# Attention and mixture-of-experts layer: the shared expert by quarters ahead of the routed loop, the bias product inside attention's last units, router logits with the weights stationary

**Trace summary.** One profiled execution on the slowest core, in us unless ns is written; L12 is line 12 of the kernel. 1 busy time (PEld: TensorE's weight loads), 2 busy tenths in 40 slices (PEclk: granted clock), 3 DMA queues, 4 the chain that ended last, 5 costly groups with the idle time before them and its releaser, 6 DMA issues. The chain is left out here.

```text
span 640.3 us, 12373 instructions
## 1 busy us (share of the span) xinstructions
PE 580.2 (91%) x3649; PEld 511.9 (80%) x3650; DVE 522.8 (82%) x1488; ACT 463.6 (72%) x1182; POOL 380.2 (59%) x483
## 2 busy tenths in 40 slices
PE   2779999999999999999999998779989887899983
PEld 2668899999999999999999996667878775688863
DVE  4978998988888988888988889449888876577756
ACT  2659788888888888888888888465666765255550
POOL 5856768856668766677766657165755447044430
PEclk9898999999999999999999999889898969999997
DMA  8863676666866668666666679577658654123317
GB/s 288 230 156 88 180 175 165 148 165 168 210 159 152 164 163 207 161 160 165 165 163 160 153 169 276 165 256 251 214 154 245 88 204 152 59 84 99 98 62 253
DMA packets 59649, 108.44 MB, mean 169 GB/s; under 512 B 10025, under 2 KB 32607, under 8 KB 59327
## 3 DMA queue, kind: packets, MB, share of 16 engines
q1 hardware_dynamic: 57711, 102.53, 59.8%
q0 software_dynamic: 1872, 5.12, 2.3%
HBM read 38.63 MB, written 18.66 MB: 89 GB/s over the span
## 5 line engine op out<-in xcount | busy, mean ns | idle before, releaser
L406 POOL TENSOR_TENSOR sc<-sc,rc 128x128 f32<-128x128 f32 (+3 forms) x256 | 176.3, 720 | 112.6 <-DVE rc L805 112.6
L644 ACT ACTIVATE sc<-sc,nm 128x128 f32<-128x128 f32 (+3 forms) x256 | 140.5, 552 | 0.0
L785 DVE CUSTOM_DVE_ANT_0 sc<-sps,madd 128x512 f32<-128x512 f32 (+3 forms) x256 | 119.5, 486 | 23.4 <-PE sps L522 21.5
L811 DVE TENSOR_TENSOR pl<-tps,ph 128x512 fp32r<-128x512 f32 (+1 forms) x192 | 111.3, 593 | 14.0 <-ACT ph L655 13.7
L522 PE MATMUL sps<-kk,qq 128*128 128x128 f32 (+3 forms) x512 | 106.4, 331 | 2.2 <-DVE mx L785 2.2
L655 ACT ACTIVATE ph<-tps 128x512 fp32r<-128x512 f32 (+1 forms) x192 | 96.4, 520 | 16.1 <-PE tps L537 15.3
L537 PE MATMUL tps<-ident,sc 128*128 128x128 f32 x640 | 94.4, 277 | 7.6 <-DVE pl L811 5.0
L522 PEld LDWEIGHTS sps<-kk,qq 128*128 128x128 f32 x512 | 81.8, 193 | 10.8 <-DVE mx L785 2.8
L537 PEld LDWEIGHTS tps<-ident,sc 128*128 128x128 f32 x640 | 74.4, 142 | 16.1 <-DVE pl L811 6.9
L550 PE MATMUL zps<-ph,vv 128*128 128x512 f32 (+3 forms) x256 | 79.6, 322 | 1.3 <-DVE pl L811 1.3
L550 PE MATMUL zps<-pl,vv 128*128 128x512 f32 (+3 forms) x256 | 73.8, 325 | 0.0
(11 more groups left out here) (194 smaller groups left out, 1388.4 us busy)
## 6 DMA issues: line engine op xcount, KB each, us to landing
kk<-kqt SPq DMA_DIRECT2D x128, 256.0 KB, 4.4
qq<-kqt SPq DMA_DIRECT2D x128, 128.0 KB, 2.4
ww<-in_w SPq DMA_DIRECT2D x18, 512.0 KB, 4.3
zt<-zz SPq DMA_DIRECT2D x32, 256.0 KB, 2.9
zs<-zt SPq DMA_DIRECT2D x8, 1024.0 KB, 6.3
s<-scales SPq DMA_DIRECT2D x1, 3456.0 KB
hb<-rows_in SPq DMA_DIRECT2D x23, 128.5 KB
rows_in<-zero SPq DMA_DIRECT2D x1, 2944.0 KB, 17.0
```

Source lines behind the costliest of these rows:

```text
L406: pool.tensor_tensor(e, e, rc[:, n % NSB, i:i + 1].to_broadcast([P, S_W[i]]), ALU.mult).then_inc(s_nrm, 1)
L644: last = act.activation(e, e, ACT.Exp, bias=nm[:, n % NSB, i:i + 1], scale=SCALE, accum_out=rs[:, n % NSB, i:i + 1])
L785: last = dve.tensor_tensor_reduce(out=sc[:, n % NSB, S_OFF[i]:S_OFF[i] + S_W[i]], in0=sps[:, where, col:col + S_W[i]], in1=madd[:, b, S_OF ...
L811: dve.tensor_tensor(pl[:, n % 2, o:o + w], tps[:, (n + m) % 2, 0:w], ph[:, n % 2, o:o + w].bitcast(F32), ALU.subtract).then_inc(s_pl[m], 1)
```

**Starting point.**

- median of 3 runs: 641.45 us (640.81 to 641.6)
- the profiled execution's own time: 642.01 us
- span in the profile: 640.3 us, granted TensorE clock 0.962 of full
- busy: PE, PEld, DVE: 580.2 us (91%), 511.9 (80%), 522.8 (82%)
- busy: ACT, POOL: 463.6 us (72%), 380.2 (59%)
- DMA: 108.44 MB, mean 169 GB/s; 253 GB/s in the last 16 us

**Reference program.**

```python
q, k, v = (einsum("bpm,hmd->bphd", inp, W) + b ...)          # q from layernorm(x), k and v from ctx
scores = where(causal, q k^T / 8, -100000.0) + mask
x = x + einsum("bqhd,hdm->bqm", softmax(scores) v, W_O) + b_O

h = layernorm(x) * gamma + beta
quant(W) = clip(round(W / scale), -1, 1) * scale             # scale: mean |W| of a row
shared = silu(h @ quant(sw1).T) @ quant(sw2).T
probs = softmax(h @ router_w.T); e = argmax(probs)
out = x + shared + max(probs) * (silu(h @ quant(ew1[e]).T) @ quant(ew2[e]).T)
```

**Patch.**

- Attention: the eight products with the value bias, the count of near rows and its flag are issued inside the last step of the last turn, on TensorE and on VectorE, instead of after all steps.
- Router: the logits of 256 tokens are computed with the router's weights as the stationary operand (6 matmuls that stream 256 columns, out 8 x 256), ScalarE copies a batch's 8 x 512 logits to SBUF, and TensorE transposes them back to 128 x 8 in four pieces. Before, 12 matmuls streamed 8 columns each against stationary tokens.
- Shared expert: all four batches are computed ahead of the loop. The out matmuls of a batch are accumulated by quarters j of the hidden width, for four token tiles in two banks, and each is followed by an in product four or five quarters ahead. The scaling and the add to x2 take two token tiles at a time.
- Order: the router's exponentials of batches 2 and 3, and what follows from them on VectorE, move behind the loop.

```diff
--- before.py
+++ after.py
@@ -572,8 +572,15 @@
                 go(transposes, 1, EVEN, 0)
                 go(transposes, 1, EVEN, 1)
 
+            def bias_product(first, end):
+                for g in range(first, end):
+                    n = pe.matmul(pps[:, 0, 0:D], early.bv[:, g:g + 1].to_broadcast([P, P]), early.wo[:, g, :], start=(g == 0), stop=(g == HP - 1))
+                if end == HP:
+                    n.then_inc(early.r_bo, 1)
+
             def step(turn, p, last):
                 go = pair(turn, p, last)
+                ending = last and p == NU - 1
                 if turn == 0 and p < 0:
                     if p > -4:
                         first_steps(p, go)
@@ -581,12 +588,22 @@
                 go(transposes, 0, EVEN, 2)
                 go(keys, 3)
                 go(scores, 1, ODD, 3)
+                if ending:
+                    pe.wait_ge(early.r_in, 48)
+                    pe.wait_ge(s_lo[V_], at(turn, s_lo[V_], NU))
+                    bias_product(0, 4)
                 go(transposes, 0, ODD, 0)
                 go(transposes, 0, ODD, 1)
                 go(weighted, 0, EVEN)
+                if ending:
+                    pe.wait_ge(s_near, 3)
+                    pe.matmul(sps[:, 0, 0:1], ones[:], nears[:], start=True, stop=True).then_inc(s_count, 1)
+                    bias_product(4, 6)
                 go(queries, 3)
                 go(scores, 2, EVEN, 0)
                 go(transposes, 0, ODD, 2)
+                if ending:
+                    bias_product(6, HP)
                 go(transposes, 1, EVEN, 0)
                 go(scores, 2, EVEN, 3)
                 go(scores, 2, EVEN, 2)
@@ -597,14 +614,6 @@
                 go(scores, 2, ODD, 2)
 
             schedule(pe, step)
-
-            pe.wait_ge(early.r_in, 48)
-            pe.wait_ge(s_lo[V_], at(HQ - 1, s_lo[V_], NU))
-            for g in range(HP):
-                last = pe.matmul(pps[:, 0, 0:D], early.bv[:, g:g + 1].to_broadcast([P, P]), early.wo[:, g, :], start=(g == 0), stop=(g == HP - 1))
-            last.then_inc(early.r_bo, 1)
-            pe.wait_ge(s_near, 3)
-            pe.matmul(sps[:, 0, 0:1], ones[:], nears[:], start=True, stop=True).then_inc(s_count, 1)
 
         @block.scalar
         def _(act):
@@ -860,6 +869,23 @@
                     go(masked_max, 2, ODD, 0)
                     go(probs_low, 1, EVEN, 1)
 
+            def count_near(turn):
+                dve.wait_ge(s_low, at(turn, s_low, NH - 1))
+                dve.scalar_tensor_tensor(out=near[:], in0=lowest[:], scalar=-W8 * FAR_BELOW, in1=future[:],
+                                         op0=ALU.add, op1=ALU.is_lt).then_inc(s_near, 1)
+                dve.wait_ge(s_near, 2)
+                dve.tensor_reduce(nears[:], near[:].rearrange("p b i -> p (b i)"), AX.X, ALU.add).then_inc(s_near, 1)
+
+            def any_near():
+                dve.wait_ge(s_count, 1)
+                dve.tensor_scalar(nears[:], sps[:, 0, 0:1], 1.0, None, ALU.min).then_inc(s_near, 1)
+                dve.wait_ge(s_near, 4)
+                dve.tensor_copy(again[:], nears[:])
+
+            def bias_row():
+                dve.wait_ge(early.r_bo, 1)
+                dve.tensor_tensor(early.rows[:, 0, :], early.rows[:, 0, :], pps[:, 0, 0:D], ALU.add).then_inc(early.r_bv, 1)
+
             def step(turn, p, last):
                 go = pair(turn, p, last)
                 if turn == 0 and p < 0:
@@ -872,6 +898,8 @@
                     mask_limits(p)
                 go(masked_max, 1, ODD, 2)
                 go(probs_low, 0, EVEN, 2)
+                if last and p == NU - 1:
+                    count_near(turn)
                 go(masked_max, 1, ODD, 1)
                 go(reciprocal, 1, EVEN)
                 go(masked_max, 1, ODD, 3)
@@ -891,21 +919,12 @@
                 go(probs_low, 1, EVEN, 0)
                 go(masked_max, 2, ODD, 0)
                 go(probs_low, 1, EVEN, 1)
+                if last and p == NU - 1:
+                    any_near()
+                    bias_row()
                 go(z_add, 0, ODD)
 
             schedule(dve, step)
-
-            dve.wait_ge(s_low, at(HQ - 1, s_low, NH - 1))
-            dve.scalar_tensor_tensor(out=near[:], in0=lowest[:], scalar=-W8 * FAR_BELOW, in1=future[:],
-                                     op0=ALU.add, op1=ALU.is_lt).then_inc(s_near, 1)
-            dve.wait_ge(s_near, 2)
-            dve.tensor_reduce(nears[:], near[:].rearrange("p b i -> p (b i)"), AX.X, ALU.add).then_inc(s_near, 1)
-            dve.wait_ge(early.r_bo, 1)
-            dve.tensor_tensor(early.rows[:, 0, :], early.rows[:, 0, :], pps[:, 0, 0:D], ALU.add).then_inc(early.r_bv, 1)
-            dve.wait_ge(s_count, 1)
-            dve.tensor_scalar(nears[:], sps[:, 0, 0:1], 1.0, None, ALU.min).then_inc(s_near, 1)
-            dve.wait_ge(s_near, 4)
-            dve.tensor_copy(again[:], nears[:])
 
     return again
 
@@ -1161,6 +1180,8 @@
         hsh = sb("hsh", [P, B, KT, S], F32R)
         token, nobody = sb("token", [P, NB], U32), sb("nobody", [P, NB])
         aps, bps, cps, dps = ps("aps"), ps("bps"), ps("cps"), ps("dps")
+        ROWS_OUT, EXPS_OUT = (1, 3, 5, 6), (2, 4, 7, 8)
+        logit_rows = ysb[0:NE].rearrange("p a d -> p (a d)")
         rps = dps[:, 0, 0:QT * NE].rearrange("p (a t e) -> p a t e", a=2, e=NE)
         nps = dps[:, 1, 0:(NT + 1) * NE].rearrange("p (t e) -> p t e", e=NE)
 
@@ -1178,12 +1199,14 @@
         f_sct, f_sum, f_out = sem("f_sct"), sem("f_sum"), sem("f_out")
         f_rt = [sem(f"f_rt{k}") for k in range(B)]
 
-        EARLY = 3
         SIZED_AFTER = 16
 
         def shared_bank(b, j):
 
-            return (aps, bps, bps, dps)[b][:, j % 2, :]
+            return (bps if b else aps)[:, j % 2, :]
+
+        def shared_sums(b):
+            return cps if b % 2 == 0 else aps
 
         UN = 4
         LEAD = range(-4, 4)
@@ -1395,11 +1418,17 @@
                 b, q = p // 2, p % 2
                 if b and q == 0:
                     pe.wait_ge(r_e, b)
-                for t in range(2):
-                    cols = slice((2 * q + t) * P, (2 * q + t + 1) * P)
-                    terms = [(hsh, wrh), (hsh, wrl), (hsl, wrh)]
-                    for g, (kt, (v, w)) in enumerate((kt, vw) for kt in range(KT) for vw in terms):
-                        last = pe.matmul(rps[:, q, t, :], v[:, b, kt, cols], w[:, kt, :], start=(g == 0), stop=(g == 2 * len(terms) - 1))
+                cols = slice(q * 2 * P, (q + 1) * 2 * P)
+                terms = [(wrh, hsh), (wrl, hsh), (wrh, hsl)]
+                for g, (kt, (w, v)) in enumerate((kt, wv) for kt in range(KT) for wv in terms):
+                    last = pe.matmul(dps[0:NE, 0, cols], w[:, kt, :], v[:, b, kt, cols], start=(g == 0), stop=(g == 2 * len(terms) - 1))
+                last.then_inc(r_log, 1)
+
+            def logit_columns(b):
+
+                pe.wait_ge(r_ez, ROWS_OUT[b])
+                for t in range(QT):
+                    last = pe.transpose(dps[:, 0, t * NE:(t + 1) * NE], logit_rows[:, t * P:(t + 1) * P], ident[0:NE, 0:NE])
                 last.then_inc(r_log, 1)
 
             def counted(b):
@@ -1447,17 +1476,26 @@
                     last = pe.matmul(shared_bank(b, j), t1[:, 0, kt, j * P:(j + 1) * P], v[:, b, kt, :], start=(g == 0), stop=(g == 3))
                 last.then_inc(g_f, 1)
 
-            def shared_out(b, t):
-                i = b * QT + t
-                pe.wait_ge(g_l, (b + 1) * FT)
-                if i > 1:
-                    pe.wait_ge(g_sc, i - 1)
-                for g, (j, v) in enumerate((j, v) for j in range(FT) for v in (uh, ul)):
-                    last = pe.matmul(aps[:, i % 2, 0:D], v[:, j, t * P:(t + 1) * P], t2[:, 0, j, :], start=(g == 0), stop=(g == 2 * FT - 1))
+            def shared_out(b, j):
+
+                pe.wait_ge(g_l, b * FT + j + 1)
+                if j == 0:
+                    if b == 0:
+                        pe.wait_ge(r_ev, 2 * NHALF + 1)
+                    if b == 1:
+                        pe.wait_ge(g_s, FT)
+                    if b > 1:
+                        pe.wait_ge(g_sc, 2 * (b - 1))
+                for t in range(QT):
+                    for v in (uh, ul):
+                        last = pe.matmul(shared_sums(b)[:, t // 2, t % 2 * D:(t % 2 + 1) * D], v[:, j, t * P:(t + 1) * P], t2[:, 0, j, :],
+                                         start=(j == 0 and t % 2 == 0 and v is uh), stop=(j == FT - 1 and v is ul), skip_group_check=True)
                 last.then_inc(g_y, 1)
 
             for t in range(NT):
                 project(t)
+                if t in (8, 12):
+                    logit_columns(t // 4 - 2)
                 if t % 2 and t >= 5:
                     logits((t - 5) // 2)
                 if t % 2 and t >= 3:
@@ -1466,6 +1504,7 @@
                     counted(t // 4 - 2)
                 if t >= 2:
                     weights(t - 2)
+            logit_columns(2)
             shared_in(0, 0)
             weights(14)
```

(91 more changed lines are left out.)

**Outcome.** The edit hardly moved the run time (-0.4%).

The changed kernel takes 640.2 us (median of 20 runs, 636.31 to 643.5) beside 641.67 us for the kernel before (20 runs, 638.76 to 646.3). The paired ratio is 0.996 with a 95% interval of 0.994 to 0.9979: 2.6 us faster, between 1.3 and 3.9. (The two medians differ by 1.5 us, which lies in the same interval.) Forecast were 5 us, with a range that ended at 640.0. Runs more than 1.5% above the fastest of their kernel count as slow and are left out of every ratio; two later runs of the kernel before are such.

What follows compares the result with a forecast made beforehand. The prediction took the chain to run through the router's weights, POOL and DVE, the shared expert's PE work and the tail's stores. Its terms -1.5 + 1 - 4.8 gave -5.3, kept as 5: 636.5 us, range 633 to 640.

Steps and rivals of the forecast that it cites:

- Border of attention and projection: Attention's end: bias product fits in slack, next stage begins up to 3.7 us earlier; 1.5 us of gain counted.
- the wait for the router's weights: Behind attention's end: 6.34 us on the chain, the transfer queued behind heads and expert weights already requested.
- Router's logits: Router: fewer matmuls, then a copy and four transposes, none on the chain of POOL and DVE; 0 counted.
- Projection stage: Between attention and shared expert: no term of its own in the forecast's sum, so no cost counted.
- Loop start: Ahead of the routed loop: interleaved quarters at about 1.9 us end near 552, so the loop starts 1 us later.
- the prediction's strongest counter-case: Ahead of the loop: chained quarters make batch 3 cost its 9 us; about 646 us in all, slower given 0.07.
- Tail: After the loop: without batch 3 adds start near 626, end at 635.5 instead of 640.3; 4.8 us less.
- the last store in this term: Kernel's end: a last store of 2.5 us after sixteen adds of 0.42 us, ending at 635.5.
- its strongest way to the other side: Loop and tail: batch 3 costs 9 us ahead, transfer-bound tail (4 MB) returns only 3; about 646 us, slower given 0.07.

**Why the prediction was wrong.**

The direction was right, the size was not: 5 us were forecast and 2.6 measured (ratio 0.996, 0.994 to 0.9979).

**The main cause of the measured gain** is the fourth batch of the shared expert, which left the tail and cost little ahead of the loop. The tail, from the loop's last scaling to the end, went from 21.41 to 17.43 us, while the loop began only 0.71 us later after the first scatter (28.96 instead of 28.25 us). Over all traces the tail is 20.5 to 21.4 us in three kernels with the old order (mean 20.9) and 17.4 to 18.6 in four with the batch ahead (mean 17.8), and the loop begins 28.5 and 28.8 us after the first scatter in the mean: -3.1 and +0.3, together -2.8 us, beside 2.6 measured. That they agree to 0.2 us is luck: the gain is known only to between 1.3 and 3.9 us, and other stretches differ by 1 us and more from trace to trace. With the shared expert's part of the change alone the kernel is as much faster as with all of it: ratio 0.996 (0.9925 to 0.9995), tail 17.76 us. With all of the change but the fourth batch put back behind the loop nothing is left: ratio 1.0002 (0.9973 to 1.0031); there the loop starts 3.2 us earlier than before, and the tail, in which the batch now runs by quarters, is 2.7 us longer (24.08). Two things make room for the fourth batch. By quarters, three batches are done before the first rows for the loop are back from DRAM: with only three ahead the loop starts 25.05 us after the first scatter, released by that transfer. (The router's exponentials for the last two batches had left this stretch as well; no run tells how much they were of it.) And the fourth batch then costs 3.9 us more. The kernel before needed 28.25 us for three batches, because TensorE waited between them:

```profile
540.00:544.00 4.00, 1.30 (x5) 0.67 (x4) 2.43 (x5) 3.51 (x6) 3.11 (x3) 0.98 0.28 99
544.00:548.00 4.00, 3.61 (x19) 3.61 (x20) 1.33 (x4) 0.00 (x0) 0.24 (x2) 0.59 0.32 99
```

```profile
540.00:544.00 4.00, 4.00 (x26) 3.57 (x26) 3.67 (x6) 2.91 (x5) 3.05 (x4) 1.00 0.30 102
544.00:548.00 4.00, 4.00 (x31) 3.76 (x30) 2.16 (x4) 2.85 (x5) 1.92 (x2) 1.00 0.29 100
```

The first two rows are the kernel before, the others the changed one: a stretch, its length, the busy time of PE, PEld, DVE, ACT and POOL, and then the granted clock. In the first pair TensorE is busy for 1.30 of 4 us, and in the next 4 us its granted clock is 0.59, partly the lower of its two levels (1.2 and 2.4 GHz); in the second pair it is never idle and the clock stays at 1.00. By the Trainium skill, TensorE: Matmul & The Clock Gate, Part 1: The HAM clock gate, the gate sets the clock by how busy TensorE has been recently, at 1.2 or 2.4 GHz; this trace agrees, with 0.59 behind the gap and 1.00 where there was none.

**Border of attention and projection: this step failed.** The prediction took 1.5 us from the bias product, because it ran last (until 416.9 us) and its flag came at 417.6. That the flag came last does not mean that it was waited for. The border did not move: 6.28 us from the last z store's issue to the first transfer of the next stage before, 6.34 after, and 6.37 with the bias product moved alone (ratio 0.9985, 0.9961 to 1.001). SyncE waits there for the last store of attention's result z, which lands 3.5 us after its issue at 413.98, at 417.5: store and flag were ready within some 0.1 us of each other, and with the flag out of the way the store held the border alone. With SyncE's wait for it moved behind the border the border shrank to 5.43 us. (That kernel's ratio is 0.9931, 0.9905 to 0.9957, but this is no measure of the border: with the bias product computed once more in the idle time, and the border at 6.29 us, it was 0.9933, 0.9903 to 0.9963.) The profile before named the releaser in a row that the prediction passed over, in which the first GpSimd instruction waited for SyncE's queue:

```profile
418.98 0.20 POOL L995 MEMSET seen_a<- 128x128 f32 x1 [13.46 <-SPq L922]
```

By the Trainium skill, DMA: Bandwidth & Descriptors, Anatomy of one DMA, a transfer has a fixed part of about 2.0 us (stated for GpSimd's path), most of it the receipt from the memory written to. The trace shows 3.4 us or more for this store of 256 KB from SyncE's queue, and does not split that time.

**What follows the border: the wait for the router's weights.** The prediction had it rightly for the kernel before, where it is 6.34 us of the chain and GpSimd's first comparison starts 7.14 us after the weights' issue. In the changed kernel it is not on the chain any more. With the bias product gone TensorE is idle for 7.8 us ahead of the next stage instead of 3.3, the stage's first 4 us ran at a granted clock of 0.50 instead of 0.59, and the comparison, which needs a result of the first 16 projections too, waited for that result and came after 7.71 us. Before and then after:

```profile
427.40 4.23 POOL L1330 TENSOR_SCALAR below<-ww,half_size 128x512 bf16<-128x512 f32 x2
```

```profile
429.17 4.46 POOL L1353 TENSOR_SCALAR below<-ww,half_size 128x512 bf16<-128x512 f32 x2 [0.80 <-DVE size L1741]
```

The same row waits for that result in all five kernels whose clock there was 0.50, and for the router's weights in the three where it was 0.57 to 0.65. So the pair of traces shows no gain here but 0.6 us of cost. That moving the bias product is its cause is likely but not shown: one kernel with the product in its old place had 0.50 and the same wait too.

**Router's logits: 0 was forecast**, and in the changed kernel the stretch from the scales' transfer to the first scatter grew by 0.16 us (8.79 to 8.95). On its own, though, that part gave a ratio of 0.9962 (0.993 to 0.9994), with a mean granted clock of 0.974 where the kernel before has 0.964. Why is open; the combination has 0.959 and shows nothing of it. That the part is worth 0 was thus not borne out when it stood alone, and the parts alone add up to more than the whole, as far as their intervals can tell.

**Projection stage: no cost was forecast, and 0.97 us shows in the trace** (102.58 to 103.55). Over eight kernels that stretch was 101.8 to 104.8 us, 104.8 in one that has no changed instruction in it. It can't be put down to the change.

**Loop start: +1 us forecast, +0.71 measured (+0.3 in the means).** Right, and the fourth batch did not cost the 9 us ahead of the loop that the prediction's strongest counter-case charged: quarters at 1.9 us forecast, 1.87 measured; end at 552 forecast, the last needed scaling ended at 553.0, in a trace whose first scatter was 2.2 us later.

**Tail: -4.8 us forecast, -3.98 measured in the pair of traces and -3.1 in the means: the last store in this term was mis-sized.** The first add came 7.3 us after the loop's last scaling (7.1 forecast) and the 16 adds took 6.42 us (6.7 forecast). The last store was put at 2.5 us, its value before (2.56), and took 3.67 (3.5 to 4.0 in all four kernels with the batch ahead, 2.5 to 2.6 in the four others). The adds now run without the shared expert's work between them, so that eight stores of 256 KB are issued in 5.91 us instead of 8.30. That alone does not do it: with the fourth batch put back behind the loop the stores are issued in 5.91 us too, and land as fast as before. Median us from issue to landing, before, in the changed kernel, and with the fourth batch put back:

```profile
out<-x SPq DMA_DIRECT2D x8, 256.0 KB, 2.1
```

```profile
out<-x SPq DMA_DIRECT2D x8, 256.0 KB, 3.6
```

```profile
out<-x SPq DMA_DIRECT2D x8, 256.0 KB, 2.1
```

What differs is the loads of y_tok ahead of them. With the fourth batch put back the last of these loads had landed at about 627.0 us, 3.3 us before the first store was issued. In the changed kernel it landed at about 632.6, 3.4 us after the first store's issue (629.22), and the transfers run without a break: from 626 to 636 us the DMA engines move 314 to 384 GB/s, with the fourth batch put back 6 GB/s between loads and stores. The adds are done at 634.73, and the end is the end of the transfers. This is the second half of what the prediction named as its strongest way to the other side, that the tail is bound by its 4 MB of transfers and returns only 3 us: the means show 3.1.

The means differ from the pair of traces by the tail before: 21.41 us in the trace that the forecast was read from, 20.5 and 20.65 in two other kernels with the same tail. (The forecast's own terms, 626 and 6.7 and 2.5, add up to 635.2 and not to its 635.5.) The terms now read, by the means: border 0 instead of -1.5, tail -3.1 instead of -4.8, loop start +0.3 instead of +1, in sum -2.8 us.

**What to carry to other kernels.**

At a border between stages look for the engine that arrives last, not for the work that ends last: a store whose landing is waited for is no busy time on any engine, and shows only as the releaser of the first instruction behind it. Work moved ahead of a point costs there only what exceeds that point's other gate (3.9 us and not 7.5), so find that gate before adding up engine time. Where stores begin while the loads ahead of them are still arriving, price both as one stream of bytes, as each store then lands later (3.6 us and not 2.1). And where work is taken out of a gap of TensorE, look at what the next stage's first products release: they may run at the lower clock.

**What the runs showed of the hardware.**

The spread of this kernel's time goes with the granted clock of TensorE: over 33 runs of the kernel before, from 638.3 to 647.4 us, time and mean clock have a correlation of -0.86, some 3.3 us for 0.01. Which of the two drives the other was not tested. A difference of 2 or 3 us between two single runs says nothing here.

A high clock at the start of a stage helps only up to the next gate: with TensorE kept busy ahead of the border, the clock in the 4 us behind it was 0.65 instead of 0.50, and TensorE's first results were no longer waited for. But GpSimd's first comparison came at 7.63 instead of 7.71 us, as it now waited for the router's weights.

The eight output stores of 256 KB land after 2.1 us in the median, issued over 5.91 us or over 8.30 us, where the loads ahead of them have landed or nearly so, and after 3.5 to 3.7 us in the four kernels where they are issued into 3.4 us and more of loads still arriving. Attention's last store of 256 KB, with 2.5 MB of loads issued right behind it, took 3.5 us.
